# Both norms moved to ScalarE, q/k/v as three rounded passes over folded weights, and the expert chain started from the low half plus x2

## The chip, the cores and the metric

The kernel is written for one Trainium2 chip and runs on one of its cores. The metric is device time in microseconds for one launch, the median of several runs. The engines are TensorE (PE: matmuls and transposes; PEld is its weight load), VectorE (DVE), ScalarE (ACT), GpSimd (POOL) and SyncE (SP, which issues most DMAs). Each engine works through its own list of instructions in order; an instruction that waits for a semaphore holds everything behind it on that engine.

## The reference

Four sequences of 512 tokens with 128 channels each pass through a cross-attention block and a mixture-of-experts block, both with a residual:

```
x = x + xattn(ctx, layernorm(x))     # queries from x; keys and values from 77 context tokens and from x
x = x + ffn(layernorm(x))
xattn: ln = layernorm(latents)*g + b ; q = ln@Wq.T ; k,v = [xn@Wkv.T , ln@Wlkv.T]
       per head (2 heads of 64): rmsnorm(q)*scale, rmsnorm(k), softmax(q k^T + mask) v ; @Wo.T + bo
ffn:   gates = softmax(x@Wg+bg) over 8 experts, top 2 ; out = sum of gate * (x@W[e] + b[e])
```

All 8 experts are computed for every token; a weight of zero drops those not chosen.

## The kernel before, in words

Each sequence (batch b) is four tiles of 128 tokens. The front of the program (first norm, q/k/v) works on eight units of two tiles, `FRONT`: unit 0 and 1 are batch 0, unit 2 and 3 batch 1, and so on. Scores, values and everything behind them go by whole batch, `REAR`. What each engine does and in which order is written out by hand in four tables, `TENSOR`, `SCALAR`, `VECTOR`, `GPSIMD`: a job is a name with two numbers (unit or batch p, part n), and in `TENSOR` also the PSUM banks it uses. Every job waits on semaphores for its inputs and, on TensorE, for its banks to be read out.

The jobs of a front unit, in the order of its data: `stats1` (DVE, mean and variance), `rstd1` (POOL, power -1/2), `apply1` (DVE, L701, writes the normalised `xh`), `xT` (PE transposes, L925), `lnT` (ACT, L516, copies the transposed tile out of PSUM with gain and bias), `qkv` (PE, L934, one f32 matmul of 384 columns per tile, which runs as two records), `sq` (ACT squares), `ssq` (DVE sums), `rq` (POOL power), `qkn` (DVE), `qkT` (PE), `qkH` and `qkL` (ACT and DVE: the rounded high part and the rest). A score needs both units of its batch. An f32 product that is to be fast is done as three passes of rounded f32 (fp32r): high by high, high by low, low by high; the scores (L982) and the experts (L1083 to L1085) are done so, q/k/v are not.

The rear of a batch: `score` n (PE), `exp` n (ACT, L587, L590), `value` n (PE, L1000), `e01` and `e23` (POOL, L441 and L448, sums of probabilities in pairs, 128x1024), `den` (PE, L1019), `dens` (ACT), `denT` (PE), `oT` (ACT), `proj` (PE, L1040), `x2` (DVE, L776 to L784), `stats2` (DVE), `rstd2` (POOL), `apply2` (DVE, L805), `l2T` (PE, L1050), `l2H` (ACT), `l2L` (DVE, L812), `gate` (PE), `gs` (ACT), `gateT` (PE), `logits`, `mark`, `top` (DVE: the gate weights `w`; `gexp` on ACT stands between), `low` and `high` (PE: experts 0 to 3 and 4 to 7 of one tile), `scale` (ACT, L637: the low half times its weights), `pair` (POOL, L474 and L475: adds the four scaled experts of two tiles), `sum` (DVE, L872: the high half, eight chained multiply-adds for two tiles, started from `x2`), `res` (POOL, L482: adds both), and the store (SP, L364).

Outside these chains stand the weights (`weights`: transposes of Wq and Wlkv, copied to `WT` by ACT), the context's keys and values (`ctx_...`, `ckv`, `ckT`), and `shift` (DVE, L668 to L671: four small operations on the gain vectors `gq_b` and `gk_b` that bound the exponent; they wait for the DMAs of L344 and L345).

Of the kernel before, what the change touches and what calls it, by code (L numbers as in the profile page):

```python
# [5 lines left out]
ALU = mybir.AluOpType  # L6
ACT = mybir.ActivationFunctionType
# [20 lines left out]
    xT 0 0 0   weights 0 0 1   xT 1 0 0   qkv 0 0 23   qkv 1 0 01   ctxT 0 0 4   xT 3 0 5   qkv 3 0 67   xT 2 0 5  # L28
    qkT 0 0 2   weights2 0 0 3   qkv 2 0 45   qkT 1 0 0   maskT 0 0 1   ckv 0 0 23   score 0 0 01   score 0 1 67
    qkT 3 0 0   value 0 0 1   score 0 2 67   qkT 2 0 4   value 0 1 -   ckT 0 0 5   score 0 3 23   value 0 2 -  # L30
    score 0 4 67   value 0 3 -   score 1 1 23   value 0 4 -   xT 5 0 0   xT 4 0 4   score 1 4 67   score 1 3 23
    qkv 5 0 45   score 1 0 67   qkv 4 0 23   score 1 2 01   value 1 0 6   den 0 0 7   proj 0 0 01   value 1 1 -
    xT 6 0 7   denT 0 0 4   value 1 2 -   qkT 5 0 5   value 1 3 -   qkT 4 0 7   value 1 4 -   xT 7 0 4   qkv 6 0 01
    score 2 3 23   score 2 1 45   qkv 7 0 67   score 2 4 23   den 1 0 4   l2T 0 0 5   score 2 0 23   score 2 2 01
    qkT 6 0 4   gate 0 0 5   value 2 0 2   qkT 7 0 3   value 2 1 -   proj 1 0 50   value 2 2 -   denT 1 0 1
    gateT 0 0 3   score 3 1 67   value 2 3 -   den 2 0 4   value 2 4 -   score 3 3 01   score 3 0 67   proj 2 0 25
    score 3 2 01   denT 2 0 3   high 0 0 4   high 0 2 6   value 3 0 7   l2T 1 0 0   value 3 1 -   high 0 3 1
    value 3 2 -   score 3 4 23   high 0 1 0   value 3 3 -   low 0 3 5   value 3 4 -   den 3 0 1   proj 3 0 23
    denT 3 0 4   gate 1 0 0   low 0 2 1   low 0 1 0   gateT 1 0 5   low 0 0 6   high 1 2 7   high 1 1 1   l2T 2 0 0
    high 1 3 4   low 1 3 5   low 1 2 6   gate 2 0 0   high 1 0 2   low 1 0 0   gateT 2 0 3   low 1 1 5   l2T 3 0 4  # L40
    low 2 2 0   low 2 3 3   gate 3 0 4   high 2 2 5   gateT 3 0 4   high 2 3 6   low 2 0 7   low 2 1 1   high 2 1 0
    high 2 0 2   low 3 2 3   low 3 3 1   high 3 3 4   low 3 0 5   high 3 2 3   low 3 1 6   high 3 0 2   high 3 1 7
"""
SCALAR = """
    lnT 0 0   weights 0 0   lnT 1 0   v 0 0   sq 0 0   sq 1 0   lnT 3 0   sq 3 0   lnT 2 0   ctxT 0 0   v 1 0   qkH 0 0
    weights2 0 0   v 3 0   qkH 1 0   sq 2 0   csq 0 0   v 2 0   exp 0 0   exp 0 1   cv 0 0   qkH 3 0   exp 0 2   qkH 2 0
    ckH 0 0   exp 0 3   exp 0 4   exp 1 1   lnT 5 0   lnT 4 0   exp 1 4   exp 1 3   sq 5 0   oT 0 0   exp 1 0   sq 4 0
    v 5 0   exp 1 2   v 4 0   dens 0 0   weH 0 0   lnT 6 0   qkH 5 0   qkH 4 0   lnT 7 0   oT 1 0   sq 6 0   exp 2 3
    exp 2 1   v 6 0   sq 7 0   exp 2 4   dens 1 0   v 7 0   l2H 0 0   exp 2 0   exp 2 2   qkH 6 0   gs 0 0   qkH 7 0
    exp 3 1   oT 2 0   exp 3 3   gexp 0 0   dens 2 0   exp 3 0   exp 3 2   l2H 1 0   exp 3 4   oT 3 0   dens 3 0  # L50
# [7 lines left out]
    qkn 1 0   qkL 0 0   cbias 0 0   qkL 1 0   ssq 2 0   qkn 3 0   ctx_ss 0 0   stats1 4 0   qkn 2 0   stats1 5 0
    ckn 0 0   stats1 7 0   stats1 6 0   ckL 0 0   qkL 3 0   qkL 2 0   apply1 4 0   apply1 5 0   ssq 5 0   ssq 4 0
    apply1 6 0   qkn 5 0   apply1 7 0   qkn 4 0   x2 0 0   qkL 5 0   qkL 4 0   stats2 0 0   ssq 6 0   apply2 0 0  # L60
    ssq 7 0   qkn 6 0   l2L 0 0   qkn 7 0   qkL 6 0   qkL 7 0   x2 1 0   logits 0 0   stats2 1 0   mark 0 0   apply2 1 0
    x2 2 0   stats2 2 0   l2L 1 0   top 0 0   sum 0 1   sum 0 0   apply2 2 0   x2 3 0   logits 1 0   mark 1 0
# [26 lines left out]
def build(nc, x, ctx, mask, lxg, lxb, llg, llb, qng, kng, Wq, Wkv, Wlkv, Wo, bo, We, be, Wg, bg, out):  # L89
# [59 lines left out]
    with ExitStack() as st:  # L149
# [102 lines left out]
        low = [sb(f"low{n}", [P, 2, C]) for n in range(2)]  # L252
        acc = [sb(f"acc{n}", [P, 2, C]) for n in range(2)]
# [867 lines left out]
```

## Time and profile before

| what | us |
|---|---|
| median of 3 runs (122.79 to 124.05) | 123.2 |
| the profiled run | 123.06 |
| its span, first to last instruction | 121.2 |
| TensorE busy | 103.4 |
| VectorE busy | 84.5 |
| GpSimd busy | 82.0 |
| ScalarE busy | 67.4 |

The profile has one execution. What follows reads it by stretches of the span, by the timeline of a stretch and by groups of instructions of one line and shape. A row's "idle" part names what released the engine; a time in brackets is how long it had stood still before. Records of TensorE overlap (a record is longer than its share of the engine), so the price of a step on TensorE is read from the start of one record to the start of the next.

### The profile page before, as it was taken

The page shows a single profiled execution, that of the slowest core. Times are in us where ns is not written, and L with a number is a line of the kernel's source. Part 1 is how long each engine was busy: PE and PEld are TensorE (multiplying, and loading weights), DVE is VectorE, ACT ScalarE, POOL GpSimd, SP SyncE. Part 2 cuts the span into 40 slices and gives each one's busy share as a digit, 9 for nine tenths or more (in the row PEclk, how much of TensorE's full clock was granted, in tenths as well). Part 3 has the DMA queues.
Part 4 walks back from the last instruction along what each step waited for, and adds up shares of the span by engine and source line. Part 5 has one row for each costly group of instructions (what it writes and reads, how often), then busy time and mean ns, then how long its engine had stood idle before and what let it go on. Part 6 is the DMA issues. An engine that isn't in the chain of part 4 may idle for free. (4 is left out here: it accounts for less than half of the span.)

```text
span 121.2 us, 2253 instructions
## 1 busy us (share of the span) xinstructions
PE 103.4 (85%) x651; PEld 57.5 (47%) x651; DVE 84.5 (70%) x334; ACT 67.4 (56%) x153; POOL 82.0 (68%) x92
## 2 busy tenths in 40 slices
PE   0089789899999999999999999999999549999900
PEld 0065455534264453455644285334676427687600
DVE  0749878986902728864453966997399997999960
ACT  1352395886589744588840284131584746595800
POOL 2565897898992899186599344692049582878792
PEclk9999999999999999999999999999999995899985
DMA  3547773000000000000000000000001002010202
GB/s 103 142 95 205 183 131 39 3 0 5 0 3 0 0 8 0 0 0 0 0 5 0 0 0 3 5 0 0 0 0 47 2 3 87 3 43 0 87 0 87
DMA packets 6685, 3.90 MB, mean 32 GB/s; under 512 B 2329, under 2 KB 6289, under 8 KB 6674
## 3 DMA queue, kind: packets, MB, share of 16 engines
q1 hardware_dynamic: 5842, 3.41, 11.0%
q10 hardware_dynamic: 832, 0.36, 1.1%
q8 instruction: 5, 0.08, 0.3%
q14 instruction: 6, 0.05, 0.1%
HBM read 2.72 MB, written 1.05 MB: 31 GB/s over the span
## 5 line engine op out<-in xcount | busy, mean ns | idle before, releaser
L587 ACT ACTIVATE probs<-PS,shift 128x1024 f32<-128x1024 f32 x16 | 17.5, 1114 | 7.2 <-issue 3.8
L637 ACT ACTIVATE scaled<-PS,w 128x128 f32<-128x128 f32 x64 | 17.6, 392 | 4.8 <-DVE w L851 3.9
L474 POOL TENSOR_TENSOR pair<-scaled 128x512 f32<-128x512 f32 x8 | 10.3, 1286 | 11.6 <-ACT scaled L637 11.4
L1000 PE MATMUL PS<-probs,V_sb 128*64 128x512 f32 x64 | 17.3, 618 | 0.0
L934 PE MATMUL PS<-WT,lnT 128*128 128x384 f32 x32 | 13.8, 565 | 0.8 <-ACT lnT L516 0.7
L1083 PE MATMUL PS<-WeH,l2H 128*128 128x512 f32 x32 | 14.4, 451 | 0.0
L407 POOL TENSOR_TENSOR rqk<-msq,half 128x8 f32<-128x8 f32 x8 | 13.3, 1657 | 0.7
L1084 PE MATMUL PS<-WeL,l2H 128*128 128x512 f32 x32 | 13.1, 410 | 0.0
L1085 PE MATMUL PS<-WeH,l2L 128*128 128x512 f32 x32 | 13.1, 409 | 0.0
L448 POOL TENSOR_TENSOR e<-probs,probs 128x1024 f32<-128x1024 f32 x4 | 9.5, 2366 | 3.2 <-ACT probs L587 3.2
L708 DVE TENSOR_REDUCE ssq<-qksq 128x8 f32<-128x512 f32 x8 | 5.5, 682 | 8.2 <-ACT qksq L524 8.2
L441 POOL TENSOR_TENSOR e<-probs,probs 128x1024 f32<-128x1024 f32 x4 | 9.5, 2372 | 1.5 <-ACT probs L587 1.5
L934 PEld LDWEIGHTS PS<-WT,lnT 128*128 128x128 f32 x32 | 6.5, 220 | 5.7 <-issue 2.8
L872 DVE SCALAR_TENSOR_TENSOR part<-PS,w,part 128x128 f32<-128x128 f32 x32 | 8.9, 340 | 0.0
L925 PE MATMUL PS<-ident,xh 128*128 128x128 f32 x16 | 3.6, 322 | 6.2 <-DVE xh L701 6.2
L1083 PEld LDWEIGHTS PS<-WeH,l2H 128*128 128x128 f32 x32 | 6.3, 197 | 4.3 <-issue 2.6
L982 PE MATMUL PS<-QH,KH 64*128 64x512 f32 x32 | 7.5, 466 | 0.4 <-DVE KL L731 0.2
L516 ACT ACTIVATE lnT<-PS,ln_cols 128x256 f32<-128x256 f32 x8 | 4.4, 562 | 5.1 <-PE PS L925 5.1
L701 DVE TENSOR_SCALAR xh<-x_sb,mv,rstd 128x128 f32<-128x128 f32 x16 | 6.8, 473 | 0.5 <-POOL rstd L400 0.5
L1085 PEld LDWEIGHTS PS<-WeH,l2L 128*128 128x128 f32 x32 | 6.3, 197 | 1.5
L805 DVE TENSOR_SCALAR l<-x,mv,rstd 128x127 f32<-128x127 f32 x16 | 6.4, 460 | 0.9 <-POOL rstd L461 0.9
L590 ACT ACTIVATE probs<-PS,cbias 77x1024 f32<-77x1024 f32 x4 | 4.4, 1111 | 4.2 <-PE PS L982 4.0
...
## 6 DMA issues: line engine op xcount, KB each, us to landing
...
```

Source lines behind the costliest of these rows:

```text
L407: pool.tensor_tensor(rqk[:, b, a:e], msq[:, b, a:e], half[:, 0:2 * H * (e - a)].rearrange("p (t h) -> p t h", h=2 * H), ALU.pow).then_inc( ...
L441: pool.tensor_tensor(e01[p % 2][:], probs[p % 2][0][:], probs[p % 2][1][:], ALU.add).then_inc(e01_made, 1)
L448: pool.tensor_tensor(e23[:], probs[p % 2][2][:], probs[p % 2][3][:], ALU.add).then_inc(e23_made, 1)
L474: step(pool.tensor_tensor(pair[:], s[:, :, 0:EH // 2], s[:, :, EH // 2:EH], ALU.add))
L587: act.activation(probs[p % 2][n][:], ps[:], ACT.Exp, bias=shift[:, 0:1], scale=1.0).then_inc(probs_made, 1)
L637: last = act.activation(scaled[k][:, n % 2, e], ps[:, e], ACT.Copy, scale=w[:, m, e:e + 1])
L872: last = dve.scalar_tensor_tensor(dst, bank("high", p, 2 * n + i)[:, e * C:(e + 1) * C], w[:, b * T + t, EH + e:EH + e + 1], src, ALU.mult ...
L934: last = pe.matmul(both("qkv", p, 0)[:, t - a, 0:3 * C], lnT[:, b % 2, t * P:(t + 1) * P], WT[:], start=True, stop=True)
L1000: last = pe.matmul(bank("value", p, 0)[h * D:(h + 1) * D, :], v, pr, start=(n == 0), stop=(n == KT - 1))
L1083: pe.matmul(dst, lH, rH, start=True, stop=False)
L1084: pe.matmul(dst, lH, rL, start=False, stop=False)
L1085: pe.matmul(dst, lL, rH, start=False, stop=True).then_inc(done, 1)
```

## The change

The first norm's and the second norm's `apply` move from VectorE to ScalarE: VectorE only makes the small `nmr` = -mean * rstd (`shift1`, `shift2`), and ScalarE computes x * rstd + nmr. Channel 127 of the normalised tile is set to 1 (as was already so in the second norm), so that gain and bias of the first norm can be folded into the q/k/v weights: one more matmul (`fold`) at the start makes the folded weights, ACT and DVE split them into `WTH` and `WTL`. The transposed tile is split in the same way (`lnT` on ACT, the new `lnTL` on DVE), and `qkv` becomes three fp32r passes. In the rear, GpSimd's `base` adds the low half and `x2`, VectorE's `sum` starts from `base` and writes the result itself, and the store waits for `sum`; `res` is gone. All four tables are written anew. In the diff, `act.`, `dve.`, `pool.` and `pe.` name the engine; `shift2_` and the old `apply2_` on VectorE read like `shift1_` and the old `apply1_`.

```diff
+            def apply1_(p, n):
+                act.wait_ge(nmr1_made, after("dve", "shift1", p))
...
+                for t in range(a, e):
+                    last = act.activation(xh[:, b % 2, t, 0:C - 1], x_sb[:, b, t, 0:C - 1], ACT.Identity, bias=nmr1[:, b, t:t + 1],
+                                          scale=rstd1[:, b, t:t + 1])
...
-                act.activation(lnT[:, b % 2, a * P:e * P], bank("xT", p, 0)[:, 0:(e - a) * P], ACT.Identity,
-                               bias=ln_cols[:, 1:2], scale=ln_cols[:, 0:1]).then_inc(lnT_made, 1)
+                act.copy(lnTH[:, b % 2, a * P:e * P], bank("xT", p, 0)[:, 0:(e - a) * P]).then_inc(lnT_made, 1)
...
+            def shift1_(p, n):
+                dve.scalar_tensor_tensor(nmr1[:, b, a:e], mv1[:, b, a:e, 0], -1.0, rstd1[:, b, a:e], ALU.mult,
+                                         ALU.mult).then_inc(nmr1_made, 1)
...
+            def WTL_(p, n):
+                dve.wait_ge(WTH_made, 1)
+                dve.tensor_tensor(WTL[:], bank("fold", 0, 0)[:, 0:3 * C], WTH[:].bitcast(F32), ALU.subtract).then_inc(WTL_made, 1)
+            def lnTL_(p, n):
...
+                dve.tensor_tensor(lnTL[:, b % 2, a * P:e * P], bank("xT", p, 0)[:, 0:(e - a) * P],
+                                  lnTH[:, b % 2, a * P:e * P].bitcast(F32), ALU.subtract).then_inc(lnTL_made, 1)
...
-            def apply1_(p, n):
-                    last = dve.tensor_scalar(xh[:, b % 2, t], x_sb[:, b, t], mv1[:, b, t, 0:1], rstd1[:, b, t:t + 1],
-                                             ALU.subtract, ALU.mult)
...
+            def apply2_(p, n):
+                act.wait_ge(nmr2_made, after("dve", "shift2", p))
+                    last = act.activation(l2[:, b % 2, t, 0:C - 1], x2[:, b, t, 0:C - 1], ACT.Identity, bias=nmr2[:, b, t:t + 1],
+                                          scale=rstd2[:, b, t:t + 1])
...
+                pe.matmul(bank("fold", 0, 0)[:, 0:3 * C], fold[:], WT[:], start=True, stop=True).then_inc(folded_done, 1)
...
-                pe.wait_ge(lnT_made, after("act", "lnT", p))
-                pe.wait_ge(WT_made, 1)
+                pe.wait_ge(lnTL_made, after("dve", "lnTL", p))
+                pe.wait_ge(WTL_made, 1)
                 for t in range(a, e):
-                    last = pe.matmul(both("qkv", p, 0)[:, t - a, 0:3 * C], lnT[:, b % 2, t * P:(t + 1) * P], WT[:],
-                                     start=True, stop=True)
+                    for k, (tokens, W) in enumerate(((lnTH, WTH), (lnTH, WTL), (lnTL, WTH))):
+                        last = pe.matmul(both("qkv", p, 0)[:, t - a, 0:3 * C], tokens[:, b % 2, t * P:(t + 1) * P], W[:],
+                                         start=(k == 0), stop=(k == 2))
...
+            def base_(p, n):
+                step(pool.tensor_tensor(pair[:], scaled[k][:, :, 0:EH // 2], scaled[k][:, :, EH // 2:EH], ALU.add))
+                step(pool.tensor_tensor(low[:], pair[:, :, 0], pair[:, :, 1], ALU.add))
...
+                pool.tensor_tensor(base[k][:], low[:], x2[:, b, a + 2 * n:a + 2 * n + 2], ALU.add).then_inc(base_made, 1)
...
+                dve.wait_ge(base_made, after("pool", "base", p, n))
-                            src = x2[:, b, t]
+                            src = base[k][:, i]
-                        dst = part[e][:, i] if e < EH - 1 else acc[k][:, i]
+                        dst = part[e][:, i] if e < EH - 1 else x2[:, b, t]
```

The tables' new order is told at the three places that matter below. First VectorE at the start. Before, its four `shift` operations (`gprod` to `shift`, waiting for `gains_in`, the DMAs of the two gain vectors) stand behind the first four units' norms:

```order
L701 TENSOR_SCALAR xh<-x_sb,mv,rstd 128x128 [waits rstd1_made]
L701 TENSOR_SCALAR xh<-x_sb,mv,rstd 128x128
L708 TENSOR_REDUCE ssq<-qksq 128x8 [waits qksq_made]
L668 TENSOR_TENSOR gprod<-gq_b,gk_b 128x64 [waits gains_in]
L669 TENSOR_REDUCE gmax<-gprod 128x1 [waits dve_step]
L670 TENSOR_SCALAR shift<-gmax 128x1 [waits dve_step]
L671 TENSOR_SCALAR shift<-shift 128x1 [waits dve_step]
L717 TENSOR_TENSOR qkn<-PS,rqk 128x512 [waits v_made,rqk_made]
```

Now they stand ahead of the split of the folded weights (`WTL`) and of the first `lnTL`:

```order
L728 SCALAR_TENSOR_TENSOR nmr1<-mv1,rstd1 128x2 [waits rstd1_made]
L697 TENSOR_TENSOR gprod<-gq_b,gk_b 128x64 [waits gains_in]
L698 TENSOR_REDUCE gmax<-gprod 128x1 [waits dve_step]
L699 TENSOR_SCALAR shift0<-gmax 128x1 [waits dve_step]
L700 TENSOR_SCALAR shift<-shift0 128x1 [waits dve_step]
L740 TENSOR_TENSOR WTL<-PS0,WTH 128x384 [waits WTH_made]
L749 TENSOR_TENSOR lnTL<-PS0,lnTH 128x256 [waits lnT_made]
```

The wait for the gain vectors has moved ahead of what the first `qkv` waits for.

Second, GpSimd around the second norm of batch 0 and 1, where `rstd` is made for VectorE. Before (`e` is `e23` or `e01` of a later batch, `x_sb` is `xbo`):

```order
L460 TENSOR_SCALAR var<-mv 128x4
L461 TENSOR_TENSOR rstd<-var,half 128x4
L448 TENSOR_TENSOR e<-probs_2,probs_3 128x1024
L460 TENSOR_SCALAR var<-mv 128x4
L461 TENSOR_TENSOR rstd<-var,half 128x4
L441 TENSOR_TENSOR e_1<-probs_0,probs_1 128x1024
L454 TENSOR_TENSOR x_sb<-x_sb,bo_b 128x512
```

Now:

```order
L473 TENSOR_SCALAR var<-mv 128x4 [waits mv2_made]
L474 TENSOR_TENSOR rstd<-var,half 128x4 [waits pool_step]
L454 TENSOR_TENSOR e_0<-probs_0,probs_1 128x1024 [waits den_done,probs_made]
L467 TENSOR_TENSOR x_sb<-x_sb,bo_b 128x512 [waits xh_made,bo_in]
L473 TENSOR_SCALAR var<-mv 128x4 [waits mv2_made]
L474 TENSOR_TENSOR rstd<-var,half 128x4 [waits pool_step]
L461 TENSOR_TENSOR e<-probs_2,probs_3 128x1024 [waits den_done,probs_made]
L454 TENSOR_TENSOR e_1<-probs_0,probs_1 128x1024 [waits den_done,probs_made]
```

and VectorE in the same place, where `nmr` waits for that `rstd` with the residual of batch 1 (`x2`, L823 to L831) behind it:

```order
L842 BN_AGGR mv<-stat 128x2 x3
L849 SCALAR_TENSOR_TENSOR nmr<-mv,rstd 128x4 [waits rstd2_made]
L823 RECIPROCAL rden<-PS 128x4 [waits denT_done,xbo_made]
L823 RECIPROCAL rden<-PS 128x4
L827 SCALAR_TENSOR_TENSOR x2a<-PS,rden,x_sb 128x128 [waits dve_step,proj_done]
```

A sum of two 128x1024 tiles stands directly behind each of the first two `rstd`, as before; what follows `rstd` on VectorE is now one operation of 128x4 in place of four of 128x127.

Third, the end of GpSimd's list. Before, the two last `res` (out `x`) close it, waiting for VectorE's `acc`:

```order
L474 TENSOR_TENSOR pair<-scaled 128x512 [waits res_made,low_made,scaled_made]
L475 TENSOR_TENSOR low<-pair 128x256 [waits pool_step]
L474 TENSOR_TENSOR pair<-scaled 128x512 [waits res_made,low_made,scaled_made]
L475 TENSOR_TENSOR low<-pair 128x256 [waits pool_step]
L482 TENSOR_TENSOR x<-low,acc 128x256 [waits acc_made,low_made] x2
```

Now `base` closes it, and VectorE's `sum` of the same two tiles waits for it:

```order
L481 TENSOR_TENSOR pair<-scaled 128x512 [waits scaled_made]
L482 TENSOR_TENSOR low<-pair 128x256 [waits pool_step]
L486 TENSOR_TENSOR base<-low,x 128x256 [waits out_made,pool_step]
```

The last addition stood behind `sum`; its like now stands ahead of it.

## Rows read from the trace of the kernel before

**Rows 1.** Busy time by stretch; columns: stretch, length, PE, PEld, DVE, ACT, POOL, clock, DMA, GB/s.

```profile
21.10:93.50 72.40, 72.09 (x505) 36.41 (x505) 48.21 (x187) 43.80 (x80) 49.44 (x42) 1.00 0.01 2
93.50:100.30 6.80, 3.26 (x27) 2.11 (x27) 6.77 (x19) 3.59 (x13) 5.02 (x8) 1.00 0.04 12
100.30:103.70 3.40, 3.40 (x10) 2.53 (x10) 2.76 (x21) 1.86 (x6) 1.03 (x2) 0.50 0.22 77
115.00:121.20 6.20, 0.00 (x0) 0.00 (x0) 2.12 (x9) 0.00 (x0) 3.91 (x5) 0.69 0.12 42
```

**Rows 2.** Timeline, late part; columns: start, us, engine, line, operation, out<-in, count.

```profile
92.38 1.29 POOL L474 TENSOR_TENSOR pair<-scaled 128x512 f32<-128x512 f32 x1
...
92.72 1.00 DVE L848 SCALAR_TENSOR_TENSOR ew<-marked,eg 128x32 f32<-128x32 f32 x1
...
97.11 3.05 DVE L805 TENSOR_SCALAR l<-x,mv,rstd 128x127 f32<-128x127 f32 x4
...
117.71 1.40 POOL L482 TENSOR_TENSOR x<-low,acc 128x256 f32<-128x256 f32 x2
```

**Rows 3.** Timeline of the start, and the first score.

```profile
7.57 0.43 SPq L345 DMA_DIRECT2D gk_b<-in_L_xattn_kn_g_dram  x1
...
7.99 4.53 PE L934 MATMUL PS<-WT,lnT 128*128 128x384 f32 x8
...
13.78 0.22 DVE L668 TENSOR_TENSOR gprod<-gq_b,gk_b 128x64 f32<-128x64 f32 x1
...
21.10 0.50 PE L982 MATMUL PS<-QH,KH 64*128 64x512 f32 x2 [0.22 <-DVE KL L731]
```

**Rows 4.** DMA issues; the last column is us from issue to landing.

```profile
gk_b<-in_L_xattn_kn_g_dram SPq DMA_DIRECT2D x1, 32.0 KB, 3.8
```

**Rows 5.** Timeline of TensorE in the middle, at full clock.

```profile
50.06 1.46 PE L934 MATMUL PS<-WT,lnT 128*128 128x384 f32 x4
51.45 0.50 PE L982 MATMUL PS<-QH,KH 64*128 64x512 f32 x2
51.78 0.40 PE L982 MATMUL PS<-QL,KH 64*128 64x512 f32 x2
...
82.79 1.08 PE L1000 MATMUL PS<-probs,cV 77*64 77x512 f32 x4
...
83.80 1.07 PE L1019 MATMUL PS<-e,ones 128*32 128x256 f32 x16
...
85.23 1.16 PE L1040 MATMUL PS<-WoT,oT 64*128 64x128 f32 x16
...
89.12 0.40 PE L1084 MATMUL PS<-WeL,l2H 128*128 128x512 f32 x1
...
89.36 0.40 PE L1085 MATMUL PS<-WeH,l2L 128*128 128x512 f32 x1
```

**Rows 6.** Groups by line and shape; columns: line, engine, operation, count | busy us, mean ns | idle.

```profile
L637 ACT ACTIVATE scaled<-PS,w 128x128 f32<-128x128 f32 x64 | 17.6, 392 | 4.8 <-DVE w L851 3.9 <-PE PS L1085 0.9
...
L441 POOL TENSOR_TENSOR e<-probs,probs 128x1024 f32<-128x1024 f32 x4 | 9.5, 2372 | 1.5 <-ACT probs L587 1.5
...
L872 DVE SCALAR_TENSOR_TENSOR part<-PS,w,part 128x128 f32<-128x128 f32 x32 | 8.9, 340 | 0.0
...
L1085 PEld LDWEIGHTS PS<-WeH,l2L 128*128 128x128 f32 x32 | 6.3, 197 | 1.5
...
L780 DVE SCALAR_TENSOR_TENSOR x2a<-PS,rden,x_sb 128x128 f32<-128x128 f32 x16 | 4.5, 344 | 0.4
...
L792 DVE BATCH_NORM_STATS2 stat<-x 128x6 f32<-128x128 f32 x16 | 3.5, 279 | 0.0
...
L731 DVE TENSOR_TENSOR KL<-PS,KH 128x256 fp32r<-128x256 f32 x8 | 3.3, 413 | 0.0
...
L812 DVE TENSOR_TENSOR l2L<-PS,l2H 128x512 fp32r<-128x512 f32 x4 | 2.7, 679 | 2.0 <-ACT l2H L614 2.0
...
L837 DVE MATCH_REPLACE8 marked<-two,PS 128x14 f32<-128x14 f32 x16 | 2.4, 162 | 0.0
```

More of the change, by code:

```diff
@@ L27 @@
 TENSOR = """
[L28 to L42, printed above, removed]
+    weights 0 0 0   fold 0 0 0   xT 1 0 1   weights2 0 0 2   xT 0 0 3   qkv 1 0 01   qkv 0 0 23   maskT 0 0 4
@@ new lines @@
+    den 1 0 0   score 2 2 23   score 2 0 01   score 2 1 45   proj 0 0 23   score 2 3 01   value 2 0 6   denT 0 0 7
+    qkT 7 0 4   qkT 6 0 5   value 2 1 -   value 2 2 -   score 2 4 01   proj 1 0 57   score 3 2 23   score 3 1 01
+    denT 1 0 4   value 2 3 -   score 3 0 23   score 3 3 01   value 2 4 -   value 3 0 7   l2T 0 0 2   value 3 1 -
+    den 2 0 3   gate 0 0 2   value 3 2 -   gateT 0 0 2   l2T 1 0 6   proj 2 0 01   score 3 4 45   denT 2 0 3
+    value 3 3 -   gate 1 0 2   den 3 0 6   value 3 4 -   gateT 1 0 0   low 0 3 1   proj 3 0 72   low 0 2 3   denT 3 0 6
@@ L46 @@
[L46 to L50, printed above, removed]
@@ L58 @@
[L58 to L62, printed above, removed]
@@ L63 @@
-    stats2 3 0   top 1 0   l2L 2 0   sum 1 1   apply2 3 0   logits 2 0   mark 2 0   l2L 3 0   top 2 0   sum 1 0
-    logits 3 0   sum 2 1   mark 3 0   top 3 0   sum 2 0   sum 3 1   sum 3 0
+    consts 0 0   stats1 1 0   stats1 0 0   fold 0 0   shift1 1 0   ctx_stats 0 0   shift1 0 0   shift 0 0   WTL 0 0
+    lnTL 1 0   stats1 3 0   stats1 2 0   lnTL 0 0   mask 0 0   shift1 3 0   ssq 1 0   shift1 2 0   ctx_apply 0 0
+    ssq 0 0   cbias 0 0   qkn 1 0   stats1 4 0   gain 0 0   lnTL 3 0   qkn 0 0   lnTL 2 0   ctx_ss 0 0   qkL 1 0
@@ new lines @@
+    qkL 0 0   ssq 2 0   ckn 0 0   shift1 4 0   ssq 3 0   qkn 2 0   stats1 7 0   stats1 6 0   qkn 3 0   stats1 5 0
+    qkL 2 0   qkL 3 0   ckL 0 0   lnTL 4 0   shift1 7 0   shift1 5 0   shift1 6 0   lnTL 5 0   ssq 4 0   lnTL 7 0
+    ssq 5 0   lnTL 6 0   qkn 4 0   qkn 5 0   qkL 4 0   ssq 6 0   qkL 5 0   ssq 7 0   qkn 6 0   qkn 7 0   x2 0 0
+    qkL 6 0   qkL 7 0   stats2 0 0   shift2 0 0   x2 1 0   stats2 1 0   l2L 0 0   shift2 1 0   logits 0 0   mark 0 0
+    l2L 1 0   top 0 0   x2 2 0   stats2 2 0   logits 1 0   mark 1 0   top 1 0   x2 3 0   shift2 2 0   stats2 3 0
@@ L65 @@
+    sum 0 1   l2L 2 0   sum 0 0   logits 2 0   shift2 3 0   mark 2 0   top 2 0   sum 1 1   l2L 3 0   sum 1 0
+    logits 3 0   mark 3 0   top 3 0   sum 2 1   sum 2 0   sum 3 1   sum 3 0
 """
 GPSIMD = """
-    ident 0 0   rstd1 0 0   blanks 0 0   rstd1 1 0   ctx_rstd 0 0   rstd1 3 0   rstd1 2 0   rq 0 0   rq 1 0   rq 3 0
-    xbo 1 0   wgS 0 0   rq 2 0   ctx_rk 0 0   rstd1 4 0   weS 0 0   rstd1 5 0   rstd1 6 0   e23 0 0   rstd1 7 0
-    e01 0 0   rq 5 0   rq 4 0   xbo 0 0   e01 1 0   e23 1 0   rstd2 0 0   rq 6 0   rq 7 0   e01 2 0   e23 2 0   weL 0 0
@@ L73 @@
+    xbo 3 0   rstd2 1 0   e23 3 0   e01 3 0   rstd2 2 0   base 0 1   base 0 0   rstd2 3 0   base 1 1   base 1 0
+    base 2 1   base 2 0   base 3 1   base 3 0
 """
@@ L251, in build @@
         pair = sb("pair", [P, 2, EH // 2, C])
[L252 to L253 removed]
+        low = sb("low", [P, 2, C])
+        base = [sb(f"base{n}", [P, 2, C]) for n in range(2)]
         part = [sb(f"part{n}", [P, 2, C]) for n in range(EH - 1)]
@@ L875, in sum_ @@
                             summed[i] = step(last)
-                last.then_inc(acc_made, 1)
+                last.then_inc(out_made, 1)
             does = dict(consts=consts_, gain=gain_, shift=shift_, mask=mask_, cbias=cbias_, stats1=stats1_,
-                        apply1=apply1_, ssq=ssq_, qkn=qkn_, qkL=qkL_, ctx_stats=ctx_stats_, ctx_apply=ctx_apply_, ctx_ss=ctx_ss_,
-                        ckn=ckn_, ckL=ckL_, x2=x2_, stats2=stats2_, apply2=apply2_, l2L=l2L_, logits=logits_, mark=mark_,
+                        shift1=shift1_, fold=fold_, WTL=WTL_, lnTL=lnTL_, ssq=ssq_, qkn=qkn_, qkL=qkL_, ctx_stats=ctx_stats_, ctx_apply=ctx_apply_, ctx_ss=ctx_ss_,
+                        ckn=ckn_, ckL=ckL_, x2=x2_, stats2=stats2_, shift2=shift2_, l2L=l2L_, logits=logits_, mark=mark_,
                         top=top_, sum=sum_)
```

153 lines of the change are left out of this document (91 added, 62 removed).

## The prediction

> **What bounds the kernel now.** I read the page first (TensorE is busy in nine slices of ten), then busy time by stretch, then TensorE's waits, then timelines. Between the first score and 93.5 TensorE is packed: 72.09 of 72.40 us [rows 1]. From 93.5 to 100.3 it works 3.26 us of 6.80, while VectorE works 6.77: there VectorE sets the pace. One cause is seen in the timeline: an operation of VectorE that reads two SBUF tensors, or runs its two-port form, stands still while a GpSimd addition runs. `ew`, 0.2 us elsewhere, took 1.00 and ended with `pair`; four `apply2` took 3.05 where the other batches need about 1.1 [rows 2]. After that idle time TensorE's clock was granted at half (1.2 GHz) for 3.4 us [rows 1]. After 115 only VectorE and GpSimd work. So three parts count: the start up to the first score (21.10), the packed middle, and a rear in which VectorE leads.
>
> The profiled run is 123.06 us, 1.86 more than its span and 0.1 under the median of 123.2. My sum gives a span; I add 1.86.
>
> **The start.** VectorE now waits for the gain vectors before `WTL` and the first `lnTL`. The second of them is issued at 7.57 and lands 3.8 us later [rows 3, 4]: 11.4. Before, VectorE came to `gprod` at 13.78, when both lay there, so the wait cost nothing. Now it stands from about 7.1 to 11.4 and all its later jobs with it (statistics of batch 1, `lnTL`), and TensorE, whose next jobs are `qkv` 1 and 0, runs dry. Then: four small operations at the 0.22 of `gprod` [rows 3], 0.9; `WTL` with 384 columns out of PSUM, between 0.41 for 256 and 0.68 for 512 [rows 6], 0.55; `lnTL` 0.41. The first `qkv` starts at 13.3, not at 7.99 [rows 3].
>
> A pass of fp32r with 512 columns takes 0.235 at full clock (89.12 to 89.36, [rows 5]), so one of 384 takes at least 0.18, and at half clock about 0.32. After about four idle microseconds I take half clock, as after the idle stretch that ended at 100.3. Two units are 12 passes: 3.85, to 17.1. (Before: 8 records from 7.99 to 12.52, [rows 3].) From the end of this pair to the first score lay 8.6 us, a chain over ScalarE, VectorE and GpSimd that is still there, with ScalarE now carrying `apply1` in it. I take 8.4, since unit 1's squares start while unit 0 is multiplied: first score at 25.5 where it was 21.10. **+4.4.** Bounds: +2.5 if the clock has risen by then, +6 if ScalarE's extra jobs add to the chain.
>
> The extra `fold` matmul, its copy and `fold` on VectorE cost nothing: they end about 7.7, under the wait for the gains. Without that cover they would cost some 2.
>
> **The packed middle.** The new order has 19 scores, 18 values, four `qkv`, six `qkT`, three `den`, two `proj` between the first score and `gateT` 0. I go from the old 72.4 and take off what now stands behind `gateT` 0: 13 expert tiles at three passes, 13 x 0.71 and some edges, 10.2; one score 0.9; two values at 1.01 and one `den` at 1.43 (82.79 to 83.80 to 85.23, [rows 5]), 3.4; two `proj` as long as one record, 1.16 [rows 5], 2.2 with overlap; transposes and gates about 2.5. That leaves 53.2. Scores now stand in eight runs, not about sixteen, and each change of shape costs 0.1 (the first step of a score after `qkv` took 0.33 (51.45 to 51.78, [rows 5]) against 0.235): -1.0.
>
> `qkv`: two f32 tiles took 1.39 (50.06 to 51.45, [rows 5]). Six fp32r passes are bounded by 0.18 each (columns in proportion, 1.06) and 0.235 (no gain from fewer columns, 1.41). I take 0.20, since a weight load alone is 0.197 [rows 6] and a pass cannot start before its weights stand: 1.2 a unit, -0.2 for each of four, -0.8. Sum 51.4: TensorE comes to `gateT` 0 at 76.9.
>
> The Trainium skill ("TensorE: Matmul & The Clock Gate", "Wait — 56ns, not 53.3ns?") puts matmuls back to back at N / 2.4 GHz plus 2.5 ns and lets the weight load run under the matmul before. By that, 0.163 a pass, an estimate from that page, a unit is 0.98 and the total below 0.9 lower, 122.0; the row of 512 columns (0.235 where the page has 0.216) does not agree with it.
>
> **The switch to the rear.** `denT` 0 leaves TensorE 16 us before that, at 60.8. On VectorE follow `x2` 0 (2.5: eight multiply-adds at 0.28 and two reciprocals, [rows 6]), two `qkL` (1.7), `stats2` (1.25), on GpSimd `rstd2` (1.35): 67.8. Behind it GpSimd starts `e01` at once, 2.37 [rows 6], and `nmr`, which reads two SBUF tensors, stands still until it ends, as `ew` did [rows 2]: 70.2, with `x2` 1 behind it. `x2` 1, `stats2`, `rstd2` again: 75.4. Then `nmr` 0.15, `apply2` on ScalarE, `gs` 0.3, and TensorE can go on with `gateT` 0.
>
> `apply2`: four activations of 127 columns with two pointers. The nearest row is `scale`, 392 ns with one pointer, 0.275 apiece when they overlap (17.6 us over 64, [rows 6]). I take 0.35 apiece, 1.5 for four; bounds 1.2 and 2.0. So `gateT` 0 goes at 77.6, 0.7 late. If `e23` gets ahead of the second `nmr`, it goes at 79.6; but then `mark`, whose copy would otherwise be held by the following `e01`, is free. Either way `mark` 0 ends at 81 (80.8 to 81.4).
>
> **The rear.** From there VectorE's list is: eight `sum` at 2.2 (eight steps at 0.278, [rows 6]), less overlap, 17.2; two `x2` 5.0; two `stats2` 2.5; three `l2L` at 0.68, 2.0; logits, marks and weights 6.7; two `nmr` 0.3. Sum 33.7. Waits: eight small operations that GpSimd can hold, between nothing and 1.0 each [rows 2], 0.3 taken, 2.4; `gexp` behind a `scale` on ScalarE 0.5; the last two sums wait for `base`, 1.5, since `pair`, `low` and now `base` stand between the last `scale` and `sum`. That is 38.1: last result at 119.1. `apply2` no longer loads VectorE (6.4 us in all before), but `sum` no longer runs beside the last additions: the old last `sum` ended before 117.2 and `res` at 119.11 [rows 2]; the removed `res` is paid back by the wait for `base`. The store took from 119.11 to 121.2, 2.1, and now too: span 121.2, time **122.9**.
>
> A run-to-run difference below 1% (121.97 to 124.43) is no change here.
>
> **Rivals.**
> *Forecast, gains given back at the start* (0.37): 121.6 to 124.4. That three passes are no cheaper than f32 is in it: 1.41 a unit, 123.7.
> *TensorE sets the end* (0.32). If VectorE keeps up once `apply2` is gone, the 93.9 us of TensorE from the first score to 115.0 lose the 3.5 of idle time, 1.7 of half clock [rows 1], 0.8 of `qkv` and 1.0 of edges: 86.9. From 25.5 that is 112.4, and with the 6.2 after it [rows 1] 118.6: **120.5**. For it: VectorE's stall in `apply2` was what starved TensorE. Against: VectorE's remaining list above.
> *Slower: half clock at `gateT` 0* (0.19). `e23` starts before the second `nmr`; TensorE stands for 2.7 us, as before 100.3, and the clock is granted at half for 3.4 us again. `l2T` 1, `proj` 2 and `denT` 2 come 2 us later, and VectorE waits for them: **125.3**. It is decided by whether `den` 2 (which releases `e23`) ends before `rstd2` of batch 1; by my sums they lie within 0.3.
> *Slower: ScalarE comes late* (0.12). In the table `apply1` of units 4 to 7 stands among the exponentials that TensorE waits for. If these activations cost 0.45 each and nothing overlaps, ScalarE has 21 us of work where TensorE has 18, and values wait 2 to 3: **125.5**. For it: ScalarE's busy time rises by about 13; against: 43.80 of 72.40 was all it had in the middle [rows 1]. The Trainium skill speaks for this one ("ScalarE: Activation LUTs", "Rules for kernel authors": additions and multiplications belong on VectorE, not ScalarE); no run here shows these activations yet.
>
> **Numbers.** Faster by over 1%: 0.33 (the second case and the lower edge of the first); within 1%: 0.35; slower: 0.32. The range takes in the second case and both slower ones: 120.0 to 126.2; the forecast's own is 121.6 to 124.4.
>
> **What would show it.** Right: `gprod` starting near 11.4 on VectorE with an idle time of some 4 us before it; the first `qkv` near 13.3 and passes 0.3 apart; the first score near 25.5; passes of 384 columns 0.2 apart later; the first 128x4 `nmr` lasting over 2 us beside `e01`; VectorE almost without idle time in the last 38 us; the last chain running `base`, `sum`, store. Wrong: gains that land by 8, a first score before 24, or TensorE packed up to the end.

## The result: slower by 1.1 per cent

The changed kernel takes 124.25 us (median of 20 runs, 123.47 to 125.79), the kernel before 122.78 (20 runs, 122.14 to 124.19). The ratio is 1.0109, 95% interval 1.0088 to 1.0131. (The ratios of this document compare undisturbed runs alone, so they are not quite the quotients of the medians.) The forecast was 122.9 and "no change": the time lies in the range, the sign was missed.

The profiled run of the changed kernel is one of its quicker ones: 123.56 us, span 121.7, 0.5 more than the span before. Its start comes first. This is VectorE's timeline, then TensorE's (start, duration, engine, line, operation, count, in brackets the idle time ahead and what ended it); they answer to [rows 3]:

```profile
11.13 0.23 DVE L697 TENSOR_TENSOR gprod<-gq_b,gk_b 128x64 f32<-128x64 f32 x1 [4.14 <-DMA gk_b<-in_L_xattn_kn_g_dram]
...
11.91 0.55 DVE L740 TENSOR_TENSOR WTL<-PS,WTH 128x384 fp32r<-128x384 f32 x1
12.37 0.41 DVE L749 TENSOR_TENSOR lnTL<-PS,lnTH 128x256 fp32r<-128x256 f32 x1
```

```profile
13.04 0.66 PE L985 MATMUL PS<-WTH,lnTH 128*128 128x384 f32 x1 [3.29 <-DVE lnTL L749]
13.49 0.52 PE L985 MATMUL PS<-WTL,lnTH 128*128 128x384 f32 x1
13.81 0.52 PE L985 MATMUL PS<-WTH,lnTL 128*128 128x384 f32 x1
...
19.42 3.07 PE L1012 MATMUL PS<-WctxT,cT 96*77 96x256 f32 x8 [0.19 <-ACT cT L566]
22.28 1.62 PE L996 MATMUL PS<-ident,qkn 128*128 128x128 f32 x8
...
25.95 0.50 PE L1033 MATMUL PS<-QH,KH 64*128 64x512 f32 x2
```

VectorE stands for 4.14 us until the gains land; TensorE's first `qkv` starts at 13.04, not 7.99, and its passes follow each other at 0.32, half the pace of the same passes later (0.175). The first score comes at 25.95, 4.85 later than before. The eight `ckv` records last 3.07 here; in the kernel before they last 1.95:

```profile
18.93 1.95 PE L961 MATMUL PS<-WctxT,cT 96*77 96x256 f32 x8
```

At the switch to the rear, GpSimd, VectorE and TensorE:

```profile
67.79 2.38 POOL L454 TENSOR_TENSOR e<-probs,probs 128x1024 f32<-128x1024 f32 x1
```

```profile
67.85 2.34 DVE L849 SCALAR_TENSOR_TENSOR nmr<-mv,rstd 128x4 f32<-128x4 f32 x1 [1.42 <-POOL rstd L474]
...
71.62 1.13 DVE L831 SCALAR_TENSOR_TENSOR x<-PS,rden,x2a 128x128 f32<-128x128 f32 x4
...
75.73 0.15 DVE L849 SCALAR_TENSOR_TENSOR nmr<-mv,rstd 128x4 f32<-128x4 f32 x1
```

```profile
72.80 1.08 PE L1051 MATMUL PS<-probs,V_sb 128*64 128x512 f32 x4 [1.70 <-DVE x L831]
...
78.29 0.33 PE L1123 MATMUL PS<-ident,gsb 128*128 128x128 f32 x1
```

The same `nmr` takes 2.34 us beside GpSimd's `e01` and 0.15 alone. Behind the held one `x2` of batch 1 is late, and with it TensorE, whose first `value` of batch 3 needs a PSUM bank that still holds `proj` 1 until `x2` 1 has read it.

Busy time by stretch (columns as in [rows 1]):

```profile
20.00:23.00 3.00, 3.00 (x11) 1.99 (x10) 1.61 (x6) 0.48 (x1) 1.95 (x4) 0.51 0.05 12
...
25.95:78.29 52.34, 49.87 (x376) 26.80 (x375) 27.74 (x85) 40.13 (x72) 41.62 (x35) 1.00 0.00 1
90.00:103.00 13.00, 12.01 (x69) 8.81 (x67) 12.50 (x57) 11.39 (x40) 11.49 (x14) 1.00 0.07 21
```

The clock was granted at half from 20 to 23 us, behind a TensorE with gaps (busy for 1.47 of the 2.00 us from 18 to 20); the 3.4 us of half clock near 100 [rows 1] are gone. In the rear VectorE still works 12.50 of 13.00 us, and TensorE 12.01. The last chain is the one that was foretold: `base` on GpSimd, then `sum` on VectorE, which waits for it (the row names no releaser, but `base` ends at 117.30), then the store.

```profile
116.58 0.72 POOL L486 TENSOR_TENSOR base<-low,x 128x256 f32<-128x256 f32 x1
```

```profile
117.39 0.61 DVE L914 SCALAR_TENSOR_TENSOR part<-PS,w,base 128x128 f32<-128x128 f32 x2 [0.68 <-issue]
```

The last part of that `sum` starts at 118.95 and lasts 0.60. So from the first score to the last result the changed kernel takes 93.6 us (25.95 to 119.55) where the kernel before takes 98.0 (21.10 to 119.11): it gains 4.4 there, and the start takes back 4.85.

### The profile page after: what moved, and what is told of

Its sections match the earlier page's. It is cut to its first block, busy times and chain, and to the rows that moved or that the text cites. A ratio compares the mean times of both kernels' runs of the same rounds, so it can differ in the third digit from the quotient of the medians.

```text
span 121.7 us, 2307 instructions
## 1 busy us (share of the span) xinstructions
PE 100.6 (83%) x669; PEld 62.4 (51%) x669; DVE 79.6 (65%) x324; ACT 78.0 (64%) x186; POOL 82.4 (68%) x94
## 3 DMA queue, kind: packets, MB, share of 16 engines
q1 hardware_dynamic: 5842, 3.41, 10.9%
## 4 chain that ended last, share of the span: by engine, by line
PE 47%; DVE 18%; ACT 11%; issue 8%; SPq 5%; POOL 5%; DMA 3%; DVEq 0%; POOLq 0%; ACTq 0%
PE PS L1051 12%; PE PS L985 9%; PE PS L1033 7%; ACT scaled L666 5%; PE PS L1070 5%; DVE part L914 4%; PE PS L996 3%; DMA gk_b<-in_L_xattn_kn_g_dram 3%; DVE x2a L827 3%; PE PS L1091 3%; PE PS L1012 3%; DVE x L831 2%; POOL pair L481 2%; SPq L349 2%; ACT xh L519 2%
## 5 line engine op out<-in xcount | busy, mean ns | idle before, releaser
L1051 PE MATMUL PS<-probs,V_sb 128*64 128x512 f32 x64 | 16.6, 611 | 1.7 <-DVE x L831 1.7
L1134 PE MATMUL PS<-WeH,l2H 128*128 128x512 f32 x32 | 13.9, 434 | 0.6 <-ACT scaled L666 0.6
L420 POOL TENSOR_TENSOR rqk<-msq,half 128x8 f32<-128x8 f32 x8 | 13.3, 1660 | 0.7
L985 PE MATMUL PS<-WTH,lnTH 128*128 128x384 f32 x16 | 6.7, 419 | 3.3 <-DVE lnTL L749 3.3
L542 ACT ACTIVATE qksq<-PS 128x512 f32<-128x512 f32 x8 | 4.8, 604 | 6.1 <-PE PS L985 6.0
L749 DVE TENSOR_TENSOR lnTL<-PS,lnTH 128x256 fp32r<-128x256 f32 x8 | 3.3, 416 | 8.2 <-ACT lnTH L535 8.2
L764 DVE TENSOR_TENSOR qkn<-PS,rqk 128x512 f32<-128x512 f32 x8 | 5.5, 692 | 4.8 <-POOL rqk L420 4.6
L1051 PEld LDWEIGHTS PS<-probs,V_sb 128*64 128x64 f32 x64 | 3.6, 135 | 7.5 <-issue 4.9
L519 ACT ACTIVATE xh<-x_sb,nmr,rstd 128x127 f32<-128x127 f32 x16 | 7.0, 499 | 0.3 <-DVE nmr L728 0.3
L630 ACT ACTIVATE l<-x,nmr,rstd 128x127 f32<-128x127 f32 x16 | 6.7, 515 | 0.5 <-DVE nmr L849 0.5
L473 POOL TENSOR_SCALAR var<-mv 128x4 f32<-128x4 f32 x4 | 0.8, 194 | 9.1 <-DVE mv L842 9.0
```

The costliest lines, as they stand in the source:

```text
L420: pool.tensor_tensor(rqk[:, b, a:e], msq[:, b, a:e], half[:, 0:2 * H * (e - a)].rearrange("p (t h) -> p t h", h=2 * H), ALU.pow).then_inc( ...
L985: last = pe.matmul(both("qkv", p, 0)[:, t - a, 0:3 * C], tokens[:, b % 2, t * P:(t + 1) * P], W[:], start=(k == 0), stop=(k == 2))
L1051: last = pe.matmul(bank("value", p, 0)[h * D:(h + 1) * D, :], v, pr, start=(n == 0), stop=(n == KT - 1))
L1134: pe.matmul(dst, lH, rH, start=True, stop=False)
```

## The experiments

For each run: its median, the ratio to the kernel before, and from its one profile the first score and the stretch from there to the start of the last `sum`. The two separate what the start costs from what the rest costs. ("Other tail": there `res`, not `sum`, comes last.)

| run | us | ratio to before (95%) | first score | stretch |
|---|---|---|---|---|
| kernel before | 122.78 | 1 | 21.10 | other tail |
| changed kernel | 124.25 | 1.0109 (1.0088 to 1.0131) | 25.95 | 93.00 |
| after_again | 124.45 | 1.0100 (1.0062 to 1.0137) | 27.98 | 92.96 |
| gains_late | 120.22 | 0.9779 (0.9748 to 0.9809) | 22.38 | 92.98 |
| gains_first | 120.95 | 0.9774 (0.9710 to 0.9838) | 24.27 | 92.93 |
| nmr_pool | 120.39 | 0.9761 (0.9718 to 0.9805) | 24.84 | 90.57 |
| both_moved | 117.23 | 0.9513 (0.9474 to 0.9551) | 22.19 | 90.57 |
| both_filled | 115.76 | 0.9438 (0.9385 to 0.9491) | 20.85 | 90.42 |
| after_filled | 122.58 | 0.9878 (0.9821 to 0.9934) | 23.99 | 94.60 |
| before_filled | 123.59 | 1.0036 (1.0005 to 1.0067) | 21.15 | other tail |
| qkv_f32 | 127.46 | none | 25.67 | 93.46 |
| apply2_vector | 131.60 | 1.0685 (1.0626 to 1.0744) | 27.07 | 100.51 |

**after_again**: no edit.

> The changed kernel once more, unchanged, as the yardstick for the other three and for how widely it scatters (123.5 to 125.8 us in 20 runs, spans 121.6 to 123.3). Theory: the scatter comes from the start, where loads and the clock meet (the rows granted half clock from 20 to 23 us in the first profile); median 124.0 to 124.5. A profile whose span is near 122.5 should then differ from the first one before 26 us and agree with it after. Rival: the scatter comes from the rear, and the two traces agree up to the first score.

Its profile is of a late run, span 123.7. TensorE:

```profile
13.43 0.66 PE L985 MATMUL PS<-WTH,lnTH 128*128 128x384 f32 x1 [3.67 <-DVE lnTL L749]
...
20.02 3.67 PE L1012 MATMUL PS<-WctxT,cT 96*77 96x256 f32 x8
23.48 1.91 PE L996 MATMUL PS<-ident,qkn 128*128 128x128 f32 x8
...
25.83 0.52 PE L985 MATMUL PS<-WTH,lnTL 128*128 128x384 f32 x1
26.15 0.48 PE L985 MATMUL PS<-WTH,lnTH 128*128 128x384 f32 x1
26.47 0.34 PE L985 MATMUL PS<-WTL,lnTH 128*128 128x384 f32 x1
26.65 0.34 PE L985 MATMUL PS<-WTH,lnTL 128*128 128x384 f32 x1
```

The gains land 0.4 later, and the half pace goes on to 26.5: `ckv`, `qkT` and the first passes of the next pair included. First score 2.03 later; from there on the two profiles agree (92.96 and 93.00). The theory held: these two runs differ in the start alone.

**gains_late**: in VectorE's table

```
-    ... shift1 0 0   shift 0 0   WTL 0 0
-    lnTL 1 0   stats1 3 0   stats1 2 0   lnTL 0 0   mask 0 0 ...
+    ... shift1 0 0   WTL 0 0
+    lnTL 1 0   stats1 3 0   stats1 2 0   lnTL 0 0   shift 0 0   mask 0 0 ...
```

> Changed kernel, with the job that waits for the gain vectors put behind the second lnTL of batch 0 in VectorE's list; nothing else moves. Theory (the wait of 4.1 us at the head of VectorE's list sets the start, and TensorE is packed behind it): first qkv at 8.3 to 9.5 us instead of 13.04, first score at 21.5 to 23 instead of 25.95, and since the middle and the rear stand unchanged behind it, 120.3 to 121.5 us where the changed kernel has 124.25. Rival (another input is late anyway, the second batch or the context, and takes the wait's place): first score at 24.5 or later and 123.0 to 124.2 us.

```profile
9.37 0.67 PE L985 MATMUL PS<-WTH,lnTH 128*128 128x384 f32 x1
9.83 0.52 PE L985 MATMUL PS<-WTL,lnTH 128*128 128x384 f32 x1
...
22.38 0.50 PE L1033 MATMUL PS<-QH,KH 64*128 64x512 f32 x2
```

The gains still land at 11.2; VectorE stands for 0.25 us until they do, and no `qkv` waits behind it. First `qkv` 3.67 earlier, first score 3.57 earlier, the rest unchanged to 0.02. This wait is enough to turn the sign: without it the change is 2.2 per cent faster than the kernel before.

**gains_first**: the order of the issues on SyncE's queue.

```
+            sp.dma_start(gq_b[:], row(qng).to_broadcast([P, D])).then_inc(gains_in, 16)
+            sp.dma_start(gk_b[:], row(kng).to_broadcast([P, D])).then_inc(gains_in, 16)
             sp.dma_start(ctx_sb[:], ctx.rearrange("b m c -> m b c")).then_inc(ctx_in, 16)
...
-            sp.dma_start(gq_b[:], row(qng).to_broadcast([P, D])).then_inc(gains_in, 16)
-            sp.dma_start(gk_b[:], row(kng).to_broadcast([P, D])).then_inc(gains_in, 16)
```

> Changed kernel, with the two transfers of the gain vectors issued ahead of the context's on SyncE's queue, and VectorE's list as it is: the wait is kept, but what it waits for comes earlier. Theory (only the landing of the gains holds the start): they land at 7 to 8.5 us, first qkv at 9 to 10, first score at 22 to 23.5, 120.0 to 121.5 us. Rival (the transfers pushed back, context and second half of the inputs, are late in turn): first score after 24, 122.5 us or more.

`gprod` starts at 8.24 and the first `qkv` at 10.13. The profiled run (119.9 us of span, where the quickest had 117.2) stayed at half pace to about 22 us, `ckv` again 3.67, so its first score is at 24.27: over what was expected, and where the rival had it. The time is as expected. Of what was pushed back, the context made VectorE wait 1.18 us and the second half of x 0.28.

**nmr_pool**: `nmr2` leaves VectorE (`shift2` leaves the table) for GpSimd.

```
+                pool.tensor_scalar(neg2[:, b, a:e], mv2[:, b, a:e, 0], -1.0, None, ALU.mult)
...
+                pool.tensor_tensor(nmr2[:, b, a:e], neg2[:, b, a:e], rstd2[:, b, a:e], ALU.mult).then_inc(nmr2_made, 1)
```

> Changed kernel, with the four products nmr2 (mean times rstd) taken from VectorE and made on GpSimd at the end of the rstd2 job, so that no two-input VectorE operation stands between rstd2 and apply2 and none is held by the addition e01 that follows. Theory (the held nmr, 2.34 us instead of 0.15, delays x2 1, and TensorE's 1.70 of waiting for x2 at 72.80 hangs on it): x2 1 starts 1.5 to 2.2 us earlier, the wait at 72.80 goes, first gateT at 76 to 77 instead of 78.29, and 122.3 to 123.3 us. Rival (VectorE's list in the rear or TensorE's work gives it back): the wait goes and the time stays within 0.5 of the changed kernel's 124.25.

GpSimd, then VectorE:

```profile
67.18 0.20 POOL L477 TENSOR_TENSOR nmr<-neg,rstd 128x4 f32<-128x4 f32 x1
67.33 2.40 POOL L455 TENSOR_TENSOR e<-probs,probs 128x1024 f32<-128x1024 f32 x1
```

```profile
66.57 0.25 DVE L826 RECIPROCAL rden<-PS 128x4 f32<-128x4 f32 x2 [1.17 <-PE PS L1082]
...
68.09 1.13 DVE L834 SCALAR_TENSOR_TENSOR x<-PS,rden,x2a 128x128 f32<-128x128 f32 x4
```

`x2` 1 no longer stands behind `nmr`: it starts 3.53 earlier in the trace, 2.42 counted from the first score. TensorE's 1.70 is gone from its waits, and the stretch falls from 93.00 to 90.57. That 2.43 is the edit (1.48 of it is there by the first `gateT`, at 75.70). The median fell by 3.9, more than expected; in its profile the other 1.11 is an earlier first score (`ckv` 1.92 us, at full pace), a stretch that the edit does not touch.

**both_moved**: the two edits.

> Changed kernel with both edits: the job that waits for the gains goes behind the second lnTL, and nmr2 is made on GpSimd. Theory (two separate waits on the path that sets the end): their gains add, 118.5 to 120.0 us, faster than the kernel before (122.8) by 2 to 3 per cent. Rival (one rear that VectorE paces, whatever reaches it): the second edit adds less than 0.5 us to the first, 120.3 to 121.5.

First score 22.19, stretch 90.57: each edit gives what it gave alone, and by medians 7.0 us together. Below what was expected, and faster than the kernel before by 4.9 per cent.

**qkv_f32**: one f32 matmul a tile, from `lnTH` and `WTH` kept in f32 (cut).

```
- for k, (tokens, W) in enumerate(((lnTH, WTH), (lnTH, WTL), (lnTL, WTH))): ...
+ pe.matmul(both("qkv", p, 0)[:, t - a, 0:3 * C], lnTH..., WTH[:], start=True, stop=True)
```

> Changed kernel, with q, k and v in one f32 matmul a tile from the folded weights instead of three rounded passes; WTL and lnTL are still made on VectorE (they come out as zeros and are not used), so that only TensorE's work differs. A unit took 1.39 us in that form in the kernel before, 2.27 at the start; now 1.06 and 1.92. Theory (TensorE's middle is packed, what it saves there reaches the end): first score 1.0 to 1.6 us later, and from the first score to the last sum 94.0 to 94.6 us instead of 93.0 (four units, 0.33 each); 126.2 to 127.2 us where the changed kernel has 124.3. Rival (the rear is VectorE's, TensorE's share is hidden): the stretch stays at 93.0 to 93.4 and the time at 125.0 to 126.0.

Its profiled run took 123.65 us and the other five 127.3 to 127.6, so I give no ratio and read the one profile; what the five spend some 3.7 us more on, no trace shows. TensorE in this kernel, then the same place in the changed one:

```profile
51.12 1.46 PE L984 MATMUL PS<-WTH,lnTH 128*128 128x384 f32 x4
52.42 0.60 PE L995 MATMUL PS<-ident,qkn 128*128 128x128 f32 x4
```

```profile
51.02 0.42 PE L985 MATMUL PS<-WTH,lnTH 128*128 128x384 f32 x1
51.28 0.34 PE L985 MATMUL PS<-WTL,lnTH 128*128 128x384 f32 x1
51.46 0.34 PE L985 MATMUL PS<-WTH,lnTL 128*128 128x384 f32 x1
51.63 0.34 PE L985 MATMUL PS<-WTH,lnTH 128*128 128x384 f32 x1
...
52.24 0.63 PE L996 MATMUL PS<-ident,qkn 128*128 128x128 f32 x4
```

From the unit to the next work: 1.30 and 1.22. A pass costs 0.175, but the first 0.26. The stretch grew by 0.46 for four units, at the rival's edge; neither price was right, a unit saves about 0.1. The first score was expected 1.0 to 1.6 later and came 0.28 earlier: `ckv` took 1.92 here, at full pace, and 3.07 in the changed kernel's profile, so this run says nothing of what f32 costs in the start.

**apply2_vector**: `apply2` stands in VectorE's table in the place of `shift2`, as four `tensor_scalar`.

> Changed kernel, with the second norm applied on VectorE again (four 128x127 operations a batch in the place of nmr2), nothing else. Theory (VectorE leads the rear, so that what it gets back is paid): 1.1 us a batch, more where a GpSimd addition holds them (before: 3.05 for four), so the stretch from the first score to the last sum goes from 93.0 to 95.0 to 97.0 us, 126 to 128.5 us. Rival (the norm lies on a chain, not on a busy engine; on VectorE it takes 1.1 where nmr2 and ScalarE take 1.8, and ScalarE is freed): the stretch is 91.8 to 93.3, 123 to 124.5 us.

```profile
68.98 4.14 DVE L841 TENSOR_SCALAR l<-x,mv,rstd 128x127 f32<-128x127 f32 x4 [1.42 <-POOL rstd L474]
```

```profile
PE PS L1044 <- DVE x L820: 3.5, 1, 3.5
...
PE PS L1094 <- DVE l L841: 2.0, 1, 2.0
```

(The second view is TensorE's waits: total us, times, longest.) Four operations that take 1.10 at 79.62 take 4.14 here, since `e01` and then `xbo` run on GpSimd; `x2` 1 comes 3.5 us too late for TensorE. At 95.45 four take 3.41. TensorE's clock was granted at 0.83 in the mean between 70 and 80 us, and at 0.85 between 93 and 103. The stretch grows by 7.5, the theory's direction at about twice its upper edge (4.0). What it had priced too low is the hold, and what it had not counted is TensorE's waits behind it (3.5 and 2.0 us where the changed kernel has 1.7 and 0.8) and the clock after them.

**both_filled**: both edits, and TensorE kept at work in the start.

```
+            def fill(times):
+                for _ in range(times):
+                    pe.transpose(PS[3][:, 1, 0:P], ident[:], ident[:])
```

`fill(10)` stands ahead of the wait for the weights, `fill(2)` behind each of `weights` and `weights2`, `fill(3)` behind `maskT`.

> The changed kernel with both earlier edits (gains behind the second lnTL, nmr2 on GpSimd), and TensorE kept at work in the start: 17 extra transposes of the identity into a bank that is not in use, 10 before the weights have landed, 2 behind each of the two weight transposes, 3 behind maskT; their results are not used. Theory (the first two qkv units run at half pace, 0.32 a pass instead of 0.175, because TensorE stood idle before, and the same cause scatters the start between runs): passes 0.18 to 0.2 apart within the first unit or from the start, the eight ckv records under 2.2 us, first score at 19 to 20.7 instead of 22.19, 114.5 to 116.4 us where both_moved had 117.2. Rival (the pace there is set by something else, or the chain over the other engines sets the first score): passes still 0.32 apart or a first score after 21.5, 117.0 to 117.8 us.

```profile
9.34 0.41 PE L996 MATMUL PS<-WTH,lnTH 128*128 128x384 f32 x1
9.59 0.33 PE L996 MATMUL PS<-WTL,lnTH 128*128 128x384 f32 x1
9.76 0.34 PE L996 MATMUL PS<-WTH,lnTL 128*128 128x384 f32 x1
...
15.51 1.92 PE L1023 MATMUL PS<-WctxT,cT 96*77 96x256 f32 x8 [0.19 <-ACT cT L569]
...
20.85 0.50 PE L1044 MATMUL PS<-QH,KH 64*128 64x512 f32 x2
```

Passes are 0.175 apart from the first pair on: the filling takes the half pace out of this start. First score 1.34 earlier, a little short of the expected 20.7; TensorE now waits 0.6 for `lnTL` and 1.0 for `cxh`. 115.76 us, 5.6 per cent under the kernel before: the quickest version.

**after_filled**: the same filling in the changed kernel, 12 more behind `xT` 0; lists and wait untouched.

> The changed kernel, its lists and its wait for the gains untouched, with TensorE kept at work through the start by 29 extra transposes of the identity into a bank not in use, 12 of them while it waits for the gains; their results are not used. Theory (of the start's 4.85 to 6.9 us over the kernel before, about 4 is the wait for the gains and the rest is half pace after it, which differs from run to run): first qkv still at 13.0 to 13.6, passes 0.18 apart from there, first score at 23.3 to 24.5 in place of 25.95 and 27.98, 121.6 to 123.0 us with runs within 1.2 us of each other, so no longer slower than the kernel before. Rival (the wait alone, with the chain over the other engines, sets the start): first score after 25.3, 123.3 us or more.

First `qkv` at 13.53 after the wait, passes 0.175 apart, first score 23.99. From the first `qkv` to the first score that is 10.46 us, against 12.91 in the changed kernel's first profile and 14.55 in after_again: half pace costs its start 2.5 to 4.1 us. The runs did not draw together (121.06 to 124.51), and by the medians of its round (122.58, the kernel before 122.87) this version stands beside the kernel before rather than ahead of it. In the profiled run TensorE's wait for `x2` cost clock as well:

```profile
71.00:76.00 5.00, 5.00 (x32) 1.76 (x36) 1.88 (x10) 1.96 (x5) 1.22 (x2) 0.66 0.01 3
```

Here the 1.70 us of idle time at 70.9 was followed by half clock, and the stretch is 1.6 longer.

**before_filled**: 17 such transposes ahead of the first work of the kernel before, 1 behind `weights`.

> The kernel before, with 18 extra transposes of the identity on TensorE, 17 ahead of its first work and 1 behind the weights' transposes; their results are not used. It tells how much half pace costs where nothing waits for the gains. Theory (the start of both kernels has it: 8 records took 4.53 us from 7.99, at full pace 2.8): first pair done in 2.7 to 3.3 us, first score at 19.3 to 20.6 instead of 21.10, 121.2 to 122.4 us where the kernel before has 122.8. Rival (its start is set by the chain over VectorE and GpSimd): first score after 20.8, 122.5 to 123.0 us.

```profile
8.12 4.15 PE L941 MATMUL PS<-WT,lnT 128*128 128x384 f32 x8
...
15.74 0.63 PE L952 MATMUL PS<-ident,qkn 128*128 128x128 f32 x4 [0.55 <-DVE qkn L717]
...
21.15 0.50 PE L989 MATMUL PS<-QH,KH 64*128 64x512 f32 x2 [0.52 <-DVE KL L731]
```

The filling did not do here what it was to do: the first pair lasts 4.15 us, where 2.7 to 3.3 were expected and the kernel before has 4.53 [rows 3]. So the run does not tell what half pace costs this kernel. The first score stays at 21.15 (21.10) and the time is 0.4 per cent longer. What little the pair gained was lost on the way, for TensorE waits longer for VectorE's `qkn` (0.55, before 0.26) and `KL` (0.52, before 0.22 [rows 3]). That speaks for the rival, a chain over VectorE that sets this start, but does not show it. Filling is no general gain.

## Why the prediction was wrong, step by step

**The step that failed is the start.** "I take 8.4 [...]: first score at 25.5 where it was 21.10. **+4.4.**" The mechanism was right: gains at 11.1 (11.4), first `qkv` at 13.04 (13.3), two units at half pace in 3.9 us (3.85). But the half pace was charged to these two units alone, and the 8.4 behind them was taken from the kernel before, whose `ckv` ran at full pace (1.95 us). It measured 9.0 and 10.6 in the two profiles (16.94 to 25.95, 17.41 to 27.98); with TensorE filled it is 7.6 (16.38 to 23.99). In the first profile the half pace ended at 16.6 and came back from 20.0 to 23.5, over `ckv`; in the second it lasted to 26.5. So the start costs 4.85 to 6.9 us, not 4.4. Against the 4.4 that the rest gains, +4.4 is a draw and 4.85 a loss: this is where the sign went. The upper bound of 6 was given to ScalarE alone, and one run passed it.

**The sum.** The span of 121.2 and the 1.86 give 123.06; 122.9 was a slip of 0.16. Start 0.45 and store 0.05 lead to the profiled 123.56, and the median run lies 0.69 above that. Two runs show that such a difference can be the start alone; that it is so in the median run is not shown. The sum was also held against 123.2, the median of three; over 20 runs the kernel before has 122.78, against which 122.9 would still have read as no change.

**The stretch** from the first score to the last result was put at 93.6 (25.5 to 119.1) and is 93.6 (25.95 to 119.55). That is luck in good part, for errors cancel:
- The first `nmr` held beside `e01`: 2.34 as foretold (2.37), and the second free, ahead of `e23`. What it delays was put at 0.7; TensorE's 1.70 for a bank behind `x2` 1 was not seen. Taking `nmr` off VectorE gives 2.43.
- What hid it: TensorE's own work up to `gateT` 0 was put at 51.4. It was busy for 49.87 of the 52.34 us from 25.95 to 78.29.
- `qkv`: 0.8 saved was too much, 0.46 is measured, in one profile. The low bound for a pass, 0.18, was right (0.175; the Trainium skill's rule gave 0.163), but each unit's first pass costs more. The reason given for 0.20, that a pass cannot start before its weights stand, fails: the load of 0.19 for the pass of 51.28 ran under the pass of 51.02.

```profile
51.10 0.19 PEld L985 LDWEIGHTS PS<-WTL,lnTH 128*128 128x128 f32 x1
```

- `apply2`: 0.41 apiece, not 0.35.
- `mark` 0 ended at 80.2, not 81; the rear took 39.4 from there, not 38.1. The last two sums waited 1.9 for `base` (1.22 and 0.68), put at 1.5.

**The rivals.** "TensorE sets the end" (120.5) did not come: TensorE was to be done 86.9 us after the first score and it ended at 115.1, 89.1 after it, the wait of 1.70 for VectorE among them. But the rear is less one-sided than the forecast has it: from 90 to 103 us VectorE is busy for 12.50 us and TensorE for 12.01, and the 7.5 that `apply2` costs back on VectorE hold GpSimd's additions and the clock with them. Which of the two paces the rear is not shown. The half-clock rival had its mechanism, half clock behind a wait of TensorE, but not at `gateT` 0 and not in the changed kernel's own profile: after_filled has it behind the wait for `x2` 1, apply2_vector twice. ScalarE late: no, its `apply` activations took 0.41 to 0.45 apiece, back to back, near the 0.45 of this rival, but TensorE's longest wait for them behind the start was 0.8. The Trainium skill ("ScalarE: Activation LUTs", "Rules for kernel authors") puts multiplications and additions on VectorE. By that rule the move of `apply2` loses; here it saves 7.5 us in this order of work, where GpSimd holds the VectorE form.

What stays open: why the half pace ends at 16.6 us in one run and at 26.5 in another, what the median run's 0.69 is, and what full pace would be worth in the kernel before.
